# Both score pairs of a step ahead of the value product, in a fused attention and feed-forward kernel

## The edit

In each turn of TensorE's program the second score pair of step k+1 is issued ahead of the value product instead of behind it. The order on the other engines, all waits, buffers and sizes are the same.

```diff
                 if 0 <= k < TOTAL:
                     for item in PLAN[k, 0]:
                         handle(item)
+                if k + 1 < TOTAL:
+                    score_pair(k + 1, 1)
                 if 1 <= k:
                     for n in PV_AT[k]:
                         pv(n)
-                if k + 1 < TOTAL:
-                    score_pair(k + 1, 1)
                 for item in PLAN[k, 1]:
                     handle(item)
```

## The computation

```python
x = x + xattn(layernorm(x), ctx)
#   q = xn @ Wq; k, v = split(concat(ctx, xn) @ Wkv)
#   dots = q k^T * 16**-0.5, masked where key > query + 77; softmax; @ v; @ Wout + bout
x = x + ffn(layernorm(x))
#   h = gelu(block_quant(x) @ block_quant(w_fc)^T + b_fc)
#   y = block_quant(h) @ block_quant(w_proj)^T + b_proj
```

## Baseline

| what | value |
|---|---|
| time, median of 3 runs | 724.85 us (722.43 to 726.45) |
| the profiled execution's time / its span | 722.43 / 720.7 us |
| TensorE (PE) busy | 607.9 us, 84% |
| ScalarE (ACT) busy | 463.3 us, 64% |
| VectorE (DVE) busy | 414.4 us, 57% |
| GpSimd (POOL) busy | 195.9 us, 27% |
| mean granted TensorE clock | 0.931 of full speed |
| chain that ended last, PE / DVE / ACT | 57% / 15% / 12% |

### Its profile

The page is one execution under the profiler, slowest core; times in us unless marked ns, Lnnn a source line. Parts: engine busy times, 40 slices in busy tenths (PEclk is TensorE's granted clock), DMA queues, the critical chain, the costliest instruction groups (busy, mean ns, idle before and its releaser), DMA issues.

```text
span 720.7 us, 11560 instructions
## 1 busy us (share of the span) xinstructions
PE 607.9 (84%) x4058; PEld 261.1 (36%) x4067; DVE 414.4 (57%) x888; ACT 463.3 (64%) x613; POOL 195.9 (27%) x272
## 2 busy tenths in 40 slices
PE   8389479789979889799899889799899799898465
PEld 4223234133345235233354235233354234233213
DVE  5503784694745758438637557538327578471575
ACT  4257346468855887487777676587766877888022
POOL 3113311143122532134142322124143432232000
PEclk9869799899999999899999879999999999999657
DMA  5996821070059521126069600126069600100000
GB/s 141 122 164 125 112 89 36 30 88 10 1 88 152 76 47 46 48 34 76 16 76 131 97 1 16 44 36 76 15 81 139 83 2 31 31 15 17 0 1 29
DMA packets 43911, 43.64 MB, mean 61 GB/s; under 512 B 3979, under 2 KB 43527, under 8 KB 43834
## 3 DMA queue, kind: packets, MB, share of 16 engines
q1 hardware_dynamic: 43834, 42.63, 38.3%
HBM read 12.12 MB, written 4.19 MB: 23 GB/s over the span
## 4 chain that ended last, share of the span: by engine, by line
PE 57%; DVE 15%; issue 12%; ACT 12%; POOL 2%; DMA 1%; SPq 0%; DVEq 0%; ACTq 0%; POOLq 0%
PE psO L1190 16%; PE psS L1205 13%; ACT probs L679 7%; PE psD L1066 7%; PE psD L1100 4%; PE psD L1135 4%; PE psD L1120 3%; PE psD L1076 3%; PE psD L1118 2%; DVE amax L833 2%; DVE hid L844 2%; POOL probs L624 1%; DMA k_stack<-k_parts 1%; DVE hq L845 1%; DVE hid L825 1%
## 5 line engine op out<-in xcount | busy, mean ns | idle before, releaser
L679 ACT ACTIVATE probs<-psS 128x1024 f32<-128x1024 f32 (+3 forms) x384 | 332.8, 908 | 186.0 <-PE psS L1205 184.8
L1205 PE MATMUL psS<-q_stack,k_stack 99*128 99x512 bf16 (+4 forms) x896 | 200.0, 330 | 40.7 <-ACT probs L679 30.0
L624 POOL TENSOR_SCALAR_AFFINE_SELECT probs<-probs 128x512 f32<-128x512 f32 (+2 forms) x160 | 100.5, 638 | 333.3 <-ACT probs L679 332.9
L1190 PE MATMUL psO<-probs,v_aug 128*17 128x512 f32 (+4 forms) x1792 | 180.2, 501 | 7.0 <-POOL probs L624 3.8
L1205 PEld LDWEIGHTS psS<-q_stack,k_stack 99*128 99x128 bf16 (+1 forms) x896 | 66.2, 102 | 190.0 <-ACT probs L679 122.4
L1190 PEld LDWEIGHTS psO<-probs,v_aug 128*17 128x17 f32 (+1 forms) x1792 | 37.2, 98 | 96.8 <-issue 81.0
L833 DVE TENSOR_REDUCE amax<-hid 128x32 f32<-128x1024 f32 x44 | 53.3, 1210 | 32.4 <-ACT hid L767 31.9
L767 ACT ACTIVATE hid<-psD 128x512 f32<-128x512 f32 x64 | 36.7, 597 | 41.5 <-PE psD L1120 41.2
L844 DVE TENSOR_TENSOR hid<-hid,magic 128x1024 f32<-128x1024 f32 x44 | 55.1, 1251 | 4.8 <-issue 3.9
L845 DVE TENSOR_TENSOR hq<-hid,magic 128x1024 bf16<-128x1024 f32 x40 | 52.2, 1305 | 1.4
L961 DVE STREAM_TRANSPOSE o_cols<-psO 128x512 f32<-128x512 f32 x32 | 22.9, 716 | 43.7 <-PE psO L1190 43.3
(11 more groups left out here) (93 smaller groups left out, 602.3 us busy)
## 6 DMA issues: line engine op xcount, KB each, us to landing
q_stack<-q_parts SPq DMA_DIRECT2D x96, 128.0 KB, 4.8
k_stack<-k_parts SPq DMA_DIRECT2D x48, 147.2 KB, 7.7
k_stack<-k_parts SPq DMA_DIRECT2D x48, 128.0 KB, 5.5
x_in<-in_x_dram SPq DMA_DIRECT2D x8, 512.0 KB, 4.6
x<-in_x_dram SPq DMA_DIRECT2D x8, 512.0 KB, 5.6
out_dram<-x SPq DMA_DIRECT2D x16, 256.0 KB, 2.2
hid<-in_L_ffn_w_fc_dram SPq DMA_DIRECT2D x1, 1024.0 KB, 17.2
hid<-in_L_ffn_w_proj_dram SPq DMA_DIRECT2D x1, 1024.0 KB, 5.1
```

What stands on the lines that cost most here:

```text
L624: last = pool.affine_select(out=tile, in_=tile, compare_op=ALU.is_ge, fill=0.0, base=first - (P * t - CTX), pattern=[[0, GH], [1, m]], cha ...
L679: act.activation(probs[:, k % PB, 2 * pair:2 * pair + 2, 0:n], psS[:, 2 * pair:2 * pair + 2, 0:n], ACT.Exp, scale=DH ** -0.5).then_inc(pro ...
L1190: last = pe.matmul(psO[SQ * j:SQ * j + VW, first - CHUNK * st.c:first - CHUNK * st.c + n], v_aug[0:rows, v_tile(st.b, st.c, t), GH * st.g ...
L1205: last = pe.matmul(psS[0:rows, j, off:off + n], k_stack[0:ROWS, GH * st.g + j, P * t:P * t + rows], q_heads(0, ROWS, st)[:, j, first - CHU ...
```

## A guess before measuring

TensorE was taken to bound the kernel through the middle, nearly level with ScalarE. Losses of 10 + 9 = 19 us, less about 4 us of masking waits and some 3 us of slack, gave 12 us slower: 737 us, range 724 to 753.

## Measured

Slower: a run takes 0.84% more time than it did.

The changed kernel takes 730.65 us (median of 20 runs, 727.83 to 735.94), the kernel before 724.3 us in the runs beside them (719.59 to 729.13). The ratio is 1.0084, 95% interval 1.0059 to 1.0109: slower by about 6 us, where 12 were forecast. The profiled execution took 730.86 us, with a span of 729.1 us.

A forecast was written before the change was run, and what follows sets the result against it.

The forecast's parts named there:

- which side: Whole kernel: slower, chance 0.70, against 0.13 faster and 0.17 within 0.5%.
- the mechanism: Second score pair follows 0.46 us behind the first, no longer behind the 1 us product; about 0.2 us missing per two steps.
- the term of 100 turns without other TensorE work at 0.1 us each: Steps without other TensorE work, 100 of 192: each loses 0.1 us to ScalarE's exponentials, 10 us together.
- the other loss term: Steps with a copy, cast or Gelu between ScalarE's exponentials: lose 0.3 to 0.6 us; 20 at 0.45 us, 9 us.
- 4 us of waits of value products: Value products' waits for GpSimd's masking, about 4 us, which a score pair would now cover; counted against the loss.
- The way to the other side: Second scores 1 us sooner let ScalarE run ahead, free banks sooner, masking fully hidden: 718 us; chance of faster 0.13.

## Looking back

### Why the prediction was wrong in its size

The main cause of the measured +6 us is the turns in which two value products come together (the double turns), 31 of them, one behind each block's opening but the first. With the new order in those turns alone the kernel took 738.27 us against 723.74, 14 us more; with the new order everywhere else and the old one there it took 714.9 us, 9 us less than before. The change as made is the sum of the two, and a large loss hides behind a small result. Part of both comes with TensorE's granted clock, which was lower in the first kernel and higher in the second. At the same clock they are, by the estimate in the last section, about 11 us lost and 4 us gained, which again add up to the whole change at the same clock, 7 us.

**Right: which side, and the mechanism.** It was said that the second score pair, moved ahead of the value product, would wait for ScalarE with the product idle behind it. At one opening, among the worst, the pair waits 1.23 us, where it waited for nothing, ahead of 16 value matmuls that take 1.84 us; that block grew by 1.0 us (22.83 to 23.83), all of it ahead of these matmuls. With the new order in the double turns alone, the second pairs of these turns wait 13.9 us in sum, where they waited for nothing, so the waits are of the size of the loss. (Over the whole kernel the waits of score matmuls rose by less, from 30.0 to 39.4 us, as others got shorter.) With the exponentials over half of their columns (half of the attention weights are left out) these waits are 7.1 us, and the same change costs about 6 us instead of 14. The Trainium skill, on the page "TensorE: Matmul & The Clock Gate", section "Step-by-step: what each phase is for", says that weight loads may be pulled ahead but that matmuls stay in program order. By that rule ready work can't pass a waiting matmul, and the trace agrees: none of the 16 value matmuls started in those 1.23 us.

**Wrong: where the loss lies, and so its size.** The step that failed is the term of 100 turns without other TensorE work at 0.1 us each, 10 of the 19 us on the loss side. It came from one full step in which TensorE (1.91 us) and ScalarE (1.87 us) were nearly level, carried to all such turns. The turns with one product did not lose: together they gained 9 us, about 4 at the same clock. The traces before and after show why the carrying over fails. From one value product to the next, in neighbouring turns with one product each and at full clock in both traces, the time could be compared in 90 places: it changed by between -0.93 and +1.33 us, and by +2.8 us in all, 0.03 us each. Only 10 of the 90 stand in turns without other TensorE work. These did grow, by 2.1 us in all, 0.2 each, but they are few: the kernel's plan has 46 turns with one product and no other TensorE work, and not 100.

**Nearly right by luck: the other loss term.** 20 turns at 0.45 us, 9 us, were put down to turns in which ScalarE has a copy or a cast between its exponentials. The turns that lose are the 31 double ones, at 14 / 31 = 0.45 us each on the mean, and what picks them out is two products in one turn. A copy alone doesn't: four of the 31 turns have a copy of 1.0 to 1.1 us between their exponentials, and their second pairs wait for nothing. The prediction never asked what stood in the queue at a block's opening, though the kernel's text says that two products come together there. In the three worst turns ScalarE's copy does add to it: with halved exponentials 0.80 us of the 1.23 stay at the opening shown, where a copy of 1.01 us stands ahead.

**Too small: what is given back.** 4 us of waits of value products were to be covered. In the traces these waits fall by 6.2 us (7.0 to 0.8), and all turns but the double ones together give 9 us. Some 5 of the 9 come with a higher granted clock. With the new order in the opening turns alone the time fell from 725.08 to 720.42 us, but no gain is left there at the same clock. In which turns the remaining 4 us lie is not shown.

**The way to the other side** that was named, 718 us through earlier scores, lies near what the kernel does once the double turns keep the old order: 714.9 us. The reason isn't borne out: ScalarE's waits for scores fell by less than 2 us there (184.8 to 183.0), and about half of the gain came with the clock, which the prediction never mentions.

**A price on TensorE itself** was not in the prediction. Eight projection matmuls take 1.73 us from start to start behind score matmuls and 1.83 us behind a value product, while a score pair is 0.09 us quicker behind a product (0.44) than behind projection matmuls (0.53). TensorE's busy time grew by 7.5 us with the change and by 7.8 us with halved exponentials, yet there the time moved by 0.8 us only; a lower clock also makes it grow, and in the block just named, at full clock, it grew by 0.2 us (21.42 to 21.61). A price that every turn pays can't be the main cause, as the turns with one product gained; its share was not isolated.

### What to carry to other kernels

When the order of a queue is changed in a loop, look at the irregular turns first: here 31 turns with a doubled group decided the sign, and the regular ones had the opposite one. A group that waits should not stand ahead of the longest ready work of its engine; ahead of a short one it cost nothing here and gained about 4 us. A change that moves the time little may be two large ones: split it by kind of turn before it is dropped or kept. And compare the parts at the same granted clock before a gain is put down to the order of the work: here one gain of 4 to 5 us was gone when that was done.

### What the hardware showed that was not expected

The granted clock belongs to the result. Over the changed kernel's runs its mean goes from 0.923 to 0.939, and the slowest run, 735.94 us, has the 0.923; runs at 0.934 take 727.8 to 730.2 us. It also differs between the kernels, and the faster ones hold the higher clock. Within one and the same kernel, taken over the runs of all of them, 0.001 more of clock goes with about 0.45 us less time. That slope gives an estimate of what each change would cost at the clock of the kernel before:

| new order in | runs, their mean clock (that of the kernel before) | time against before | at the same clock (estimate) |
|---|---|---|---|
| all turns | 21, 0.931 (0.930) | +6 us | +7 us |
| double turns only | 6, 0.923 (0.930) | +14 us | +11 us |
| single turns only | 6, 0.939 (0.930) | -9 us | -4 us |
| opening turns only | 12, 0.939 (0.929) | -4 to -5 us | 0 us |

Runs at one clock say the same. At a clock of 0.927 the kernel before took 725.0 to 727.3 us (four runs), with the change 731.5 to 734.0 us (five), and with the new order in the double turns alone 735.3 and 735.9 us. At 0.940 it took 717.8 us, and with the new order in the single turns alone 714.5 and 717.2 us. Whether the order of the work moved the clock, and by what, stays open: the kernel that waits most held the lowest clock, but the kernel with the new order in the opening turns alone held a high one with more waits of score matmuls than before (33.8 us against 30.0).

At the kernel's end the clock fell with idleness. Stretches of the kernel before (busy time by engine, then the clock):

```profile
600.00:666.00 66.00, 60.70 (x467) 21.76 (x466) 35.99 (x68) 55.19 (x66) 17.24 (x24) 1.00 0.08 26
666.00:700.00 34.00, 16.38 (x71) 8.08 (x71) 20.67 (x48) 5.05 (x7) 4.02 (x7) 0.59 0.00 1
```

TensorE was busy 60.70 of 66 us at a clock of 1.00, then 16.38 of 34 us at 0.59, most of that stretch at 1.2 GHz. The Trainium skill's page "TensorE: Matmul & The Clock Gate", section "What's actually happening", says that a gate with two levels follows how busy the array has lately been; these two rows agree.
